# Two summing layers of a graph network: from 16 gathered and 36 dense chunks a turn to 12 and 40

## The chip, the core and the metric

One core of a Trainium2 chip runs the whole program. The metric is the time on the device in microseconds, the median of several runs. The engines named here are PE (matrix products; PEld is its loading of weights), DVE (vector), ACT (activation and copies), POOL (issues the gathers) and SP (issues the other transfers).

## The reference

A graph of 6250 nodes with 128 features and 206250 edges (`src`, `dst`, `edge_weight`), sorted by destination. Layers 1 and 2 are graph convolutions, layer 3 takes a weighted maximum:

```python
h = x @ W.T
deg = segment_sum(ones, dst_a);  dinv = rsqrt(deg)         # self-loops added
out = segment_sum(h[src_a] * (dinv[src_a]*dinv[dst_a])[:, None], dst_a) + b
# L0_gnn: conv(W1), relu, conv(W2);   x = layernorm(x + L0_gnn(x))
# L1_gnn: msg = x[src]*edge_weight; pooled = relu(msg @ pool_w.T + pool_b)
#         aggregate = maximum(segment_max(pooled, dst), 0)
#         out = relu(concat([x, aggregate]) @ final_w.T + final_b)
# x = layernorm(x + L1_gnn(x))
```

The change concerns only the segment sums of the two convolutions (`k = 0` and `k = 1` in the kernel; layer 1 and layer 2 in the text). The third (`k = 2`) is not touched.

## The kernel before

The program is written engine by engine: each engine has its own list of instructions and its own loops, and semaphores order them. Edges are cut into chunks of 128, and 52 chunks (`TURN_CH`) make a turn; 31 turns (`FT`) cover all edges. Since edges are sorted, a chunk touches at most 6 consecutive destinations (`WIN`), so a chunk's result is 6 columns of 128 features. A turn's result is thus 312 columns (`TC`), 96 of them (`PC`) from its first 16 chunks (`POOL_CH`) and 216 (`DC`) from the other 36 (`DENSE_CH`). The two kinds of chunks are worked out differently.

**Gathered chunks.** POOL fetches the 128 source rows of a chunk from a table in HBM by an indirect DMA (`fill`, L743) into the buffer `got`, four chunks (a unit) to a slot, four slots. PE multiplies each chunk's rows by a 128 x 6 matrix that places each edge on its destination (`products`, L1041). A turn has 4 units (`UNITS`), and PE does one behind each of the dense chunks 6, 15, 24 and 33 (`PRODUCTS_AT`). DVE copies the indices a turn ahead (`next_window`, L1440). POOL may refill a slot when the product of the turn before that used it is done.

**Dense chunks.** No row is fetched. All 49 tiles of the table stand in SBUF as three bf16 parts. For each chunk DVE makes two one-hot matrices (L1509, L1511), PE multiplies them to a matrix of counts with 294 columns (6 for each tile; a "build", L1075), and ACT copies it to `counts` as bf16 (L856). Once a turn's counts are there, PE applies them: for each of 49 tiles and 3 parts one matmul with 216 columns moving, 147 a turn, all summed in `bank_a` (`apply`, L1028). They are spread over the next turn's chunks, some four behind each build. The counts depend only on the graph, so layer 1 stores them to HBM (SP, L546), 2.7 MB a turn, and layer 2 only reads them back (`load_counts`, L532, issued when the applies of the turn before are done) and applies them (`reuse`, L1053). Layer 2 has no builds.

**Behind both.** DVE scans the gathered columns (L1470) and then the dense ones (L1477) as one running segmented sum, one scan of each kind a turn. PE turns the columns back (L1067) at chunk 20, ACT copies them, SP stores them to `col_rows`. After the last turn a node stage gathers the last column of each node from `col_rows` (POOL, L735; DVE L1641 takes them up), and makes the next table. The first six of its seven groups are gathered early: the first group waits until the first two slots of `got` are done with in the last turn, the second for all.

Each engine's turns stand in a loop of two turns (`turn_pairs`). POOL's and PE's parts are tied in two places:

```python
def unit(s, h, pair):
    return (h * UNITS + s) % SLOTS, 2 * UNITS // SLOTS * pair + (h * UNITS + s) // SLOTS
...
for s in range(UNITS):
    wait_alone(pool, turned[k], i * UNITS + s - SLOTS + 1)
    fill(unit(s, h, pair)[0], idx_turn[:, h, s * GC:(s + 1) * GC])
```

Of the kernel before, what the change touches and what calls it, by code (L numbers as in the profile page):

```python
# [34 lines left out]
SLOTS = 4  # L35
# [1 line left out]
Z_PART = TILES // 2  # L37
GROUPS = ROUNDS * SLOTS
WIN = 6
POOL_CH = 16  # L40
DENSE_CH = 36
TURN_CH = POOL_CH + DENSE_CH
CELLS = TILES * WIN
CELL_BLOCKS = -(-CELLS // P)
MID = TILES * WIN // 4 * 2
UNITS = POOL_CH // GC
FT = -(-EDGES // (P * TURN_CH))
PC, DC = POOL_CH * WIN, DENSE_CH * WIN
TC = PC + DC
# [6 lines left out]
HEADS = -(-EDGES // GE)  # L56
TG = 7
TURNS = TILES // TG
PRODUCTS_AT = (6, 15, 24, 33)
BLEND = 9  # L60
MIXED = -(-EDGES // GE)
BLENDS = MIXED // (BLEND + 1)
# [18 lines left out]
def program(nc, x, src, dst, edge_weight, w1, b1, w2, b2, pool_w, pool_b, final_w, final_b, out):  # L81
    with ExitStack() as ctx:
        def sb(name, shape, dt=F32):
            return ctx.enter_context(nc.sbuf_tensor(name, shape, dt))
# [28 lines left out]
        def part(shape, dt=F32):  # L113
            n = 1
            for d in shape[1:]:
                n *= d
            w = n * (2 if dt == BF16 else 4) // 4
            v = region[:, taken[0]:taken[0] + w]
            taken[0] += w
            v = v if dt == F32 else v.bitcast(dt)  # L120
            if len(shape) == 3:
                return v.rearrange("p (a b) -> p a b", b=shape[2])
            if len(shape) == 4:
                return v.rearrange("p (a b c) -> p a b c", b=shape[2], c=shape[3])
            return v
# [25 lines left out]
        hot_cell = part([P, 4, CELLS + CELLS % 2], BF16)  # L151
        hot_off = part([P, 2, POOL_CH, WIN])
        col_m = part([P, 2, TC], BF16)
# [75 lines left out]
        idx_win = sb("idx_win", [P, SLOTS, GC], U32)  # L229
        idx_turn = sb("idx_turn", [P, 2, POOL_CH], U32)  # L230
        got = sb("got", [P, SLOTS, GC, F])
# [77 lines left out]
        def sems(name, n):  # L309
            return [sem(f"{name}{k}") for k in range(n)]  # L310
# [5 lines left out]
        turned = sems("turned", 3)  # L316
# [55 lines left out]
        def wait(eng, s, n):  # L372
            if not isinstance(n, int) or n > 0:
                eng.wait_ge(s, n)
# [3 lines left out]
        def wait_alone(eng, s, n):  # L378
            wait(eng, s, n)
            eng.sem_inc(passed[eng.engine], 1)  # L380
# [25 lines left out]
        def turn_pairs(eng, body):  # L406
            for i in range(4):
                body(i, i % 2, i // 2, i < 2)
            with eng.Fori(2, FT // 2) as n:
                body(2 * n, 0, n, False)  # L410
                body(2 * n + 1, 1, n, False)
            body(FT - 1, 0, FT // 2, False)


        def unit(s, h, pair):
            return (h * UNITS + s) % SLOTS, 2 * UNITS // SLOTS * pair + (h * UNITS + s) // SLOTS

# [69 lines left out]
        def _(sp):  # L489
# [40 lines left out]
            for k in range(3):  # L530
# [4 lines left out]
                def short():  # L535
                    m = col_mask.rearrange("c j -> (c j)").rearrange("(a e) -> a e", a=1)

                    def turn(i, h, pair, first):
# [5 lines left out]
                        if k == 0:  # L544
                            sp.wait_ge(kept[k], (i + 1) * DENSE_CH)
                            sp.dma_start(kept_counts[bass.ds(i * P, P), :],  # L546
# [122 lines left out]
        def _(pool):  # L669
# [30 lines left out]
            for k in range(3):  # L700
# [18 lines left out]
                def gather_early():  # L719

                    pool.wait_ge(stored[k][0], 32 * ((FT - LATE + 1) // 2))
                    pool.wait_ge(stored[k][1], 32 * ((FT - LATE) // 2))
                    for i in range(TURNS):
                        h = i % 2
                        if i < 2:
                            pool.wait_ge(turned[k], (FT - 1) * UNITS + (2, UNITS)[i])
                        till = (FT - LATE) * TC
                        if i == TURNS - 1:
                            till = FT * TC
                            for b in range(2):  # L730
                                pool.wait_ge(stored[k][b], 32 * ((FT + 1 - b) // 2))
                        pool.wait_ge(node_win_ready, k * WINDOWS + i + 1)
                        wait_alone(pool, agg_made, i + k * TURNS - 1)
                        for j in range(TG):
                            nc.gpsimd.indirect_dma_start(  # L735
                                node_got[:, h, j, :], None, col_rows[k][0:till, :],
                                bass.IndirectOffsetOnAxis(ap=node_win[:, h, j:j + 1], axis=0))\
                              .then_inc(node_gathered[h], 16)

                def fill(s, window):  # L740

                    for c in range(GC):
                        nc.gpsimd.indirect_dma_start(  # L743
                            got[:, s, c, :], None, table[k][:, :],
                            bass.IndirectOffsetOnAxis(ap=window[:, c:c + 1], axis=0))\
                          .then_inc(gathered[k][s], 16)

                def short():
                    def turn(i, h, pair, first):
                        pool.wait_ge(win_ready[k], i + 1)  # L750
                        for s in range(UNITS):
                            wait_alone(pool, turned[k], i * UNITS + s - SLOTS + 1)
                            fill(unit(s, h, pair)[0], idx_turn[:, h, s * GC:(s + 1) * GC])

                    turn_pairs(pool, turn)
                    gather_early()
# [40 lines left out]
        def _(act):  # L797
# [20 lines left out]
            for k in range(3):  # L818
                def short():
# [27 lines left out]
                    def turn(i, h, pair, first):  # L847
                        if k == 1:
                            keep_rows(i, h, pair)
                            return  # L850
                        for j in range(DENSE_CH):
                            act.wait_ge(built[k], i * DENSE_CH + j + 1)
                            if j == 0:
# [126 lines left out]
        def _(pe):  # L980
# [36 lines left out]
            for k in range(3):  # L1017
                def short():
                    def apply(i, h, n, pieces):

                        if n == 0:
                            pe.wait_ge(kept[k], (i + 1) * DENSE_CH)
                            wait(pe, scanned[k], 2 * (i - 1))
                            pe.wait_ge(parts_done[k], TURNS)
                        lo, hi = TILES * n // pieces, TILES * (n + 1) // pieces
                        for a in range(lo, hi):
                            for q in range(3):
                                mm = nc.tensor.matmul(bank_a[:, h, 0:DC], parts[:, q, a, :],  # L1028
                                                      counts[h][:, a, :], start=(a == 0 and q == 0),
                                                      stop=(a == TILES - 1 and q == 2))  # L1030
                        if n == pieces - 1:
                            mm.then_inc(applied[k], 1)

                    def products(i, h, pair, s):

                        wait(pe, scanned[k], 2 * i - 1)
                        slot, uses = unit(s, h, pair)
                        pe.wait_ge(gathered[k][slot], (uses + 1) * 16 * GC)
                        pe.wait_ge(off_ready[k], i + 1)
                        for c in range(s * GC, (s + 1) * GC):  # L1040
                            mm = nc.tensor.matmul(bank_d[:, 1, c * WIN:(c + 1) * WIN], got[:, slot, c % GC, :],  # L1041
                                                  hot_off[:, h, c, :], start=True, stop=True)
                        mm.then_inc(turned[k], 1)

                    def reuse(i, h, pair, first):
# [4 lines left out]
                        for j in range(DENSE_CH):  # L1050
                            for a in range(TILES * j // DENSE_CH, TILES * (j + 1) // DENSE_CH):
                                for q in range(3):
                                    mm = nc.tensor.matmul(bank_a[:, h, 0:DC], parts[:, q, a, :],  # L1053
                                                          counts[h][:, a, :], start=(a == 0 and q == 0),
                                                          stop=(a == TILES - 1 and q == 2))
                            if j in PRODUCTS_AT:
                                products(i, h, pair, PRODUCTS_AT.index(j))
                            if j == 20 and not (isinstance(i, int) and i == 0):
# [12 lines left out]
                    def turn(i, h, pair, first):  # L1071
                        for j in range(DENSE_CH):
# [4 lines left out]
                            if not (first and h == 0):  # L1077
                                apply(i - 1, 1 - h, j, DENSE_CH)
                            if j in PRODUCTS_AT:
                                products(i, h, pair, PRODUCTS_AT.index(j))  # L1080
                            if j == 20 and not first:
# [145 lines left out]
        def _(dve):  # L1227
# [198 lines left out]
            for k in range(3):  # L1426
# [7 lines left out]
                def short():  # L1434
                    if k == 0:
                        dve.wait_ge(masks_stored, 48)
                    def next_window(i, h):

                        wait_alone(dve, turned[k], (i - 1) * UNITS)
                        nc.vector.tensor_copy(idx_turn[:, h, :], src_t[:, bass.ds(i * TURN_CH, POOL_CH)])\  # L1440
                           .then_inc(win_ready[k], 1)
# [343 lines left out]
```

## Time and profile before

| | us |
|---|---|
| median of 3 runs | 3639.63 (3638.58 to 3640.69) |
| the profiled execution | 3640.16 |
| its span, first to last instruction | 3638.4 |
| layer 1, turns (178 to 890) | 712 |
| node stage of layer 1 (890 to 982) | 92 |
| layer 2, turns (982 to 1608) | 626 |
| node stage of layer 2 (1608 to 1718) | 110 |
| layer 3, groups of edges (1718 to 3540) | 1822 |

Before 178 us lie the preparation of indices and turn 0 of layer 1. Over the whole span PE is busy 86%, POOL 69%, DVE 61% and ACT 36%. Busy time is a mean; what bounds a stage is read from what its engines wait for. An idle gap stands in brackets behind a row of the timeline, with what ended it; "issue" is a gap for which the profile shows no releaser.

### The profile page before, as it was taken

Reading aid. Unit: us, or ns where it says so; the run is one execution under the profiler, and the core shown is the slowest. Engines: PE = TensorE matmul, PEld = TensorE weight load, DVE = VectorE, ACT = ScalarE, POOL = GpSimd, SP = SyncE. Lnnn points to the kernel's source line nnn. Section 1 sums busy time; section 2 is a strip of 40 time slices with the busy share of each in tenths; the row PEclk is TensorE's granted clock in tenths of the full one; section 3 lists DMA queues with packets and bytes.
Section 4 is the critical chain, followed back from the end, with each engine's and each line's share of the span. In section 5 each row is a group of like instructions: output and inputs, shape, how many; then the busy total and the mean of one; then the engine's idle time right before and its main releaser. Section 6 shows DMA issues by size and latency. Waiting matters only on the chain.

```text
span 3638.4 us, 79374 instructions
## 1 busy us (share of the span) xinstructions
PE 3140.1 (86%) x22288; PEld 2261.8 (62%) x22288; DVE 2231.0 (61%) x6415; ACT 1318.6 (36%) x3403; POOL 2524.1 (69%) x2661
## 2 busy tenths in 40 slices
PE   3399999999489999975999999999999999999983
PEld 1188888888488989875455555555555555555543
DVE  5688888886400000028677777777777777777767
ACT  5366666665200000004333333333333333333330
POOL 4566666665477777773777777777777777777765
PEclk9999999999699999987999999999999999999996
DMA  7354555545356555552555555555555555555552
GB/s 204 104 172 165 175 174 175 174 169 176 97 184 211 196 203 187 209 159 58 135 148 145 145 145 147 146 145 147 147 145 147 147 148 144 146 145 146 146 136 71
DMA packets 291048, 560.67 MB, mean 154 GB/s; under 512 B 65717, under 2 KB 178610, under 8 KB 282978
## 3 DMA queue, kind: packets, MB, share of 16 engines
q1 hardware_dynamic: 204082, 376.46, 31.4%
q0 software_dynamic: 86832, 182.82, 20.6%
q8 instruction: 36, 0.59, 0.1%
q14 instruction: 98, 0.80, 0.1%
HBM read 344.93 MB, written 214.10 MB: 154 GB/s over the span
## 4 chain that ended last, share of the span: by engine, by line
PE 61%; issue 10%; DMA 9%; POOL 8%; DVE 7%; ACT 4%; DVEq 1%; ACTq 0%; SPq 0%; POOLq 0%
PE bank_d L1166 22%; PE bank_a L1053 12%; PE bank_a L1028 9%; POOL got L743 7%; DMA got<-table,idx_win 7%; PE bank_d L1041 6%; PE bank_c L1075 4%; PE bank_b L1134 3%; PE bank_a L1142 2%; ACT got L901 2%; PE bank_c L1142 2%; DMA region<-dst_rows,head_idx 1%; DVE region L1511 1%; PE bank_b L1067 1%; DVE scan L1477 1%
## 5 line engine op out<-in xcount | busy, mean ns | idle before, releaser
L743 POOL DMA_INDIRECT got<-table,idx_win x1452 | 1376.6, 948 | 486.7 <-issue 370.3
L1166 PE MATMUL bank_d<-region 128*128 128x512 bf16 x5880 | 1354.9, 384 | 0.0
L743 POOL DMA_INDIRECT got<-table,idx_turn x992 | 945.0, 953 | 466.9 <-issue 309.3
L1166 PEld LDWEIGHTS bank_d<-region 128*128 128x128 bf16 x5880 | 583.0, 99 | 633.6 <-issue 29.8
L1568 DVE TENSOR_SCALAR region<-bank_d 128x512 bf16<-128x512 bf16 x1960 | 704.3, 412 | 55.0 <-PE bank_d L1166 36.0
L901 ACT ACTIVATE got<-got,wgt_t 128x128 f32<-128x128 f32 x1452 | 463.7, 390 | 308.2 <-DMA got<-table,idx_win 307.0
L895 ACT COPY rows<-bank_b 128x512 f32<-128x512 f32 x403 | 235.9, 585 | 829.2 <-PE bank_b L1134 823.8
L1579 DVE TENSOR_TENSOR_SCAN scan<-mask,scan,bank_a 128x512 f32<-128x512 bf16 x241 | 308.1, 1278 | 192.4 <-PE bank_a L1142 192.0
L1511 DVE TENSOR_SCALAR region<-bank_d,cell_t 128x294 bf16<-128x294 bf16 x1116 | 402.8, 361 | 0.0
L1075 PE MATMUL bank_c<-region 128*128 128x294 bf16 x1116 | 326.9, 293 | 60.3 <-DVE region L1511 58.7
L1470 DVE TENSOR_TENSOR_SCAN scan<-region,scan,bank_d 128x96 f32<-128x96 bf16 x60 | 24.8, 414 | 550.9 <-PE bank_d L1041 549.4
L1509 DVE TENSOR_SCALAR region<-bank_d,low_t 128x128 bf16<-128x128 bf16 x1116 | 309.5, 277 | 78.4 <-PE bank_c L1075 63.6
L1041 PE MATMUL bank_d<-region,got 128*128 128x6 f32 x1984 | 252.7, 252 | 53.4 <-issue 48.1
L1028 PE MATMUL bank_a<-region 128*128 128x216 bf16 x2352 | 294.8, 257 | 0.0
L856 ACT CAST region<-bank_c 128x294 bf16<-128x294 f32 x576 | 232.3, 406 | 169.2 <-PE bank_c L1075 160.5
L1041 PEld LDWEIGHTS bank_d<-region,got 128*128 128x128 f32 x1984 | 251.6, 199 | 58.3 <-issue 52.0
L1028 PE MATMUL bank_a<-xin,region 128*128 128x216 bf16 x2205 | 279.7, 256 | 0.0
L1053 PE MATMUL bank_a<-region 128*128 128x216 bf16 x2352 | 254.6, 269 | 14.1 <-DVE region L1667 14.1
L856 ACT CAST xin<-bank_c 128x294 bf16<-128x294 f32 x540 | 218.5, 406 | 121.0 <-PE bank_c L1075 113.2
L842 ACT COPY rows<-bank_b 128x256 f32<-128x256 f32 x62 | 23.3, 375 | 626.3 <-PE bank_b L1067 626.3
L1134 PE MATMUL bank_b<-ident,scan 128*128 128x128 f32 x1612 | 248.3, 278 | 0.5 <-DVE scan L1579 0.5
L1053 PEld LDWEIGHTS bank_a<-region 128*128 128x128 bf16 x2352 | 233.8, 106 | 21.8 <-issue 14.4
(189 smaller groups left out, 3088.8 us busy)
## 6 DMA issues: line engine op xcount, KB each, us to landing
scan_rows<-rows SPq DMA_DIRECT2D x403, 256.0 KB
mask<-max_mask SPq DMA_DIRECT2D x363, 128.0 KB
kept_counts<-region SPq DMA_DIRECT2D x16, 2646.0 KB
region<-kept_counts SPq DMA_DIRECT2D x16, 2646.0 KB
kept_counts<-xin SPq DMA_DIRECT2D x15, 2646.0 KB
xin<-kept_counts SPq DMA_DIRECT2D x15, 2646.0 KB, 10.0
got<-table,idx_win POOLq DMA_INDIRECT x1452
got<-table,idx_turn POOLq DMA_INDIRECT x992
```

What stands on the lines that cost most here:

```text
L743: nc.gpsimd.indirect_dma_start(got[:, s, c, :], None, table[k][:, :], bass.IndirectOffsetOnAxis(ap=window[:, c:c + 1], axis=0))\
L856: nc.scalar.copy(counts[h][:, :, j * WIN:(j + 1) * WIN], build[j % 2].rearrange("p (a l) -> p a l", l=WIN)).then_inc(kept[k], 1)
L901: a = nc.scalar.activation(got[:, q % RING, c, :], got[:, q % RING, c, :], ACT.Copy, scale=wgt_t[:, bass.ds(g * GC + c, 1)])
L1028: mm = nc.tensor.matmul(bank_a[:, h, 0:DC], parts[:, q, a, :], counts[h][:, a, :], start=(a == 0 and q == 0), stop=(a == TILES - 1 and q = ...
L1041: mm = nc.tensor.matmul(bank_d[:, 1, c * WIN:(c + 1) * WIN], got[:, slot, c % GC, :], hot_off[:, h, c, :], start=True, stop=True)
L1053: mm = nc.tensor.matmul(bank_a[:, h, 0:DC], parts[:, q, a, :], counts[h][:, a, :], start=(a == 0 and q == 0), stop=(a == TILES - 1 and q = ...
L1075: nc.tensor.matmul(build[j % 2], hot_low[:, j % 4, :], hot_cell[:, j % 4, 0:CELLS], start=True, stop=True).then_inc(built[k], 1)
L1134: a = nc.tensor.transpose(bank_b[:, b, c * P:(c + 1) * P], scan[:, b, c * P:(c + 1) * P], ident[:, :])
L1166: a = nc.tensor.matmul(pick_bank, parts[:, n, t, :], hot_src[:, t % HOTS, :], start=(t == 0 and n == 0), stop=(t == TILES - 1 and n == 2))
L1509: nc.vector.tensor_scalar(hot_low[:, j % 4, :], iota[:, MID:MID + P], low_t[:, bass.ds(c, 1)], None, ALU.is_equal)
L1511: nc.vector.tensor_scalar(hot_cell[:, j % 4, 0:CELLS], iota, cell_t[:, bass.ds(c, 1)], None, ALU.is_equal).then_inc(hot_ready[k], 1)
L1568: nc.vector.tensor_scalar(hot_src[:, t % HOTS, :], digits, t + 1.0, None, ALU.is_equal)\
```

## The change

A turn keeps 52 chunks and 31 turns. It now has 12 gathered chunks (3 units, 72 columns) and 40 dense ones (240 columns). The products stand behind the dense chunks 8, 21 and 34. Of the four slots the summing layers use three, slot s for unit s of every turn, as before (with 4 units and 4 slots the old formula gave slot s too); POOL's wait before a refill is, as before, for the same unit of the turn before. The number of gathers in a layer falls from 496 to 372, that of builds in layer 1 rises from 1116 to 1240, and that of applying matmuls stays at 4557 a layer, with 240 columns each. The dense scan has 240 columns, the gathered one 72. The counts of a turn grow from 2.71 to 3.01 MB.

```diff
-POOL_CH = 16
-DENSE_CH = 36
+POOL_CH = 12
+DENSE_CH = 40
...
-PRODUCTS_AT = (6, 15, 24, 33)
+PRODUCTS_AT = (8, 21, 34)
...
         def unit(s, h, pair):
-            return (h * UNITS + s) % SLOTS, 2 * UNITS // SLOTS * pair + (h * UNITS + s) // SLOTS
+            return s, 2 * pair + h
...
                         for s in range(UNITS):
-                            wait_alone(pool, turned[k], i * UNITS + s - SLOTS + 1)
+                            wait_alone(pool, turned[k], (i - 1) * UNITS + s + 1)
                             fill(unit(s, h, pair)[0], idx_turn[:, h, s * GC:(s + 1) * GC])
```

## Rows read from the trace of the kernel before

**Rows 1.** The page's first line: the span.
```profile
span 3638.4 us, 79374 instructions
```

**Rows 2.** Busy time by stage: stretch, length, engines' busy us (instructions), clock, DMA share, GB/s.
```profile
178.00:890.00 712.00, 687.58 (x6622) 612.39 (x6620) 579.84 (x2272) 448.76 (x1138) 450.16 (x478) 1.00 0.51 173
890.00:982.00 92.00, 40.15 (x219) 35.47 (x217) 52.73 (x172) 26.48 (x32) 37.41 (x40) 0.66 0.41 131
982.00:1608.00 626.00, 574.48 (x5642) 560.02 (x5642) 41.89 (x124) 15.90 (x61) 472.63 (x501) 0.93 0.55 190
1608.00:1718.00 110.00, 66.12 (x396) 60.02 (x396) 79.01 (x291) 45.80 (x58) 47.66 (x46) 0.74 0.33 91
```

**Rows 3.** DVE's gathered scans: ns min/median/max, first and last start.
```profile
L1470 DVE TENSOR_TENSOR_SCAN scan<-region,scan,bank_d x60: 411/414/416, 202.6 to 1605.7; 128x96 f32<-128x96 bf16 x60
L1470 DVE TENSOR_TENSOR_SCAN scan<-region,bank_d x2: 344/348/352, 177.6 to 1005.3; 128x96 f32<-128x96 bf16 x2
```

**Rows 4.** Layer 2, POOL: its waits in all, and two gathers of the timeline.
```profile
POOL got L743 <- issue: 139.3, 457, 0.3
...
1217.78 0.94 POOL L743 DMA_INDIRECT got<-table,idx_turn  x1 [0.30 <-issue]
1219.03 0.94 POOL L743 DMA_INDIRECT got<-table,idx_turn  x1 [0.31 <-issue]
```

**Rows 5.** Layer 2, PE's timeline in a turn without waits: start, us, instructions merged.
```profile
1076.34 0.97 PE L1041 MATMUL bank_d<-region,got 128*128 128x6 f32 x8
1077.16 3.49 PE L1053 MATMUL bank_a<-region 128*128 128x216 bf16 x36
1080.49 0.97 PE L1041 MATMUL bank_d<-region,got 128*128 128x6 f32 x8
...
1093.57 0.97 PE L1041 MATMUL bank_d<-region,got 128*128 128x6 f32 x8
```

**Rows 6.** Layer 2, PE's timeline where it waited.
```profile
1119.55 1.03 PE L1041 MATMUL bank_d<-region,got 128*128 128x6 f32 x8 [3.85 <-issue]
1120.43 3.61 PE L1053 MATMUL bank_a<-region 128*128 128x216 bf16 x21
```

**Rows 7.** Layer 2, busy time in stretches: during a read of counts, and behind PE's wait.
```profile
1214.00:1222.00 8.00, 8.00 (x88) 8.00 (x86) 0.04 (x1) 0.00 (x0) 6.13 (x7) 1.00 0.98 368
...
1240.00:1244.00 4.00, 4.00 (x27) 3.47 (x27) 0.00 (x0) 0.00 (x0) 2.83 (x3) 0.57 0.22 63
```

**Rows 8.** Layer 1, PE's timeline: two builds with three applies between them.
```profile
511.97 0.29 PE L1075 MATMUL bank_c<-region 128*128 128x294 bf16 x1
...
512.38 0.29 PE L1075 MATMUL bank_c<-region 128*128 128x294 bf16 x1
```

**Rows 9.** Layer 1, DVE's timeline: gathered scans two turns apart.
```profile
484.11 0.41 DVE L1470 TENSOR_TENSOR_SCAN scan<-region,scan,bank_d 128x96 f32<-128x96 bf16 x1
...
531.31 0.41 DVE L1470 TENSOR_TENSOR_SCAN scan<-region,scan,bank_d 128x96 f32<-128x96 bf16 x1
```

**Rows 10.** Layer 1, waits: who for whom, us in all, times, longest.
```profile
DVE region L1483 <- issue: 32.5, 12, 2.9
PE bank_c L1075 <- DVE region L1511: 24.3, 40, 1.2
```

**Rows 11.** Layer 3, PE's timeline: matmuls of 512 columns and what follows them.
```profile
2200.07 3.40 PE L1166 MATMUL bank_d<-region 128*128 128x512 bf16 x15
2203.31 0.60 PE L1142 MATMUL bank_a<-ident,got 128*128 128x128 f32 x4
```

**Rows 12.** Layer 1, turn 0, PE's timeline: the first product.
```profile
136.72 1.87 PE L1041 MATMUL bank_d<-region,got 128*128 128x6 f32 x8 [2.75 <-DMA got<-table,idx_turn]
```

**Rows 13.** Node stage of layer 1, timeline: the reads of counts, and DVE's wait.
```profile
899.40 1.62 SPq L532 DMA_DIRECT2D region<-kept_counts  x1
...
916.17 1.93 DVE L1641 SCALAR_TENSOR_TENSOR agg<-got,has,own 128x128 f32<-128x128 f32 x7 [8.28 <-DMA got<-col_rows,node_win]
```

**Rows 14.** End of layer 2, POOL's timeline: the first node gather.
```profile
1602.28 0.94 POOL L735 DMA_INDIRECT got<-col_rows,node_win  x1 [0.30 <-issue]
```

## Prediction

> **What bounds the kernel now.** I read four views in this order. First the busy time by stage [rows 2]: the change touches the two summing layers and nothing of the third. In the first layer (178 to 890 us) PE is busy 687.6 of 712 us at full clock, POOL 450. In the second (982 to 1608 us) both look loaded (PE 574.5, POOL 472.6 of 626), and the clock is not full (0.93). A mean does not say which ends last, so next come the turn lengths. DVE's scan of the gathered part runs once a turn, 31 times a layer [rows 3]: 177.6 is turn 0 of layer 1, 1005.3 turn 0 of layer 2, 1605.7 its turn 30. Layer 2 therefore takes (1605.7 - 1005.3) / 30 = 20.01 us a turn. Third, POOL's instructions in layer 2: a gather of 128 rows starts every 1.25 us [rows 4] (1217.78 to 1219.03), and 457 of its idle gaps are the fixed 0.3 us step between two gathers, the longest 0.3: inside the layer POOL never stands still. 16 gathers x 1.25 = 20.0 us, the turn to within 0.01. **Layer 2 is bound by POOL.** Fourth, PE in the same stretch: where it doesn't wait, a turn takes 1093.57 - 1076.34 = 17.23 us [rows 5]. Every second turn it stops for 2 to 4 us at the second product (the row shows 3.85), and its next 21 matmuls then take 3.61 us instead of some 2 [rows 6]; the granted clock after such a stop is 0.57, near the lower level of 1.2 GHz [rows 7]. These stops are PE's share of waiting for POOL, not a bound of their own.
>
> Layer 1 is different: PE works nearly through. Two turns take 531.31 - 484.11 = 47.20 us [rows 9], 23.6 a turn, above POOL's 20.0. PE's own work by the prices below is 147 x 0.0925 + 36 x 0.125 + 4 x 0.82 = 21.4 of it; the rest is hand-overs and waits for DVE's one-hot pairs (PE 24.3 us in 40 waits), most of them after DVE's scans and at the loop's jump, where DVE stands still for 2.7 us (32.5 in 12) [rows 10]. **Layer 1 is bound by PE.**
>
> So the change moves work from the engine that bounds layer 2 onto the engine that bounds layer 1. The question is the price on either side.
>
> **Prices of one unit.** Applying counts: 36 matmuls of 216 columns run from 1077.16 to 1080.49, so 92.5 ns each; a product unit (4 chunks, 8 instructions) takes 1077.16 - 1076.34 = 0.82 us [rows 5]. A build with three apply matmuls takes 512.38 - 511.97 = 0.41 us [rows 8], less 3 x 0.0925 = 0.13 for the build of 294 columns; I take 0.125. For 240 columns I need a slope: 15 matmuls of 512 columns take 2203.31 - 2200.07 = 3.24 us [rows 11], 216 ns each. (216 - 92.5) / 296 = 0.417 ns a column, so 240 columns cost 102.5 ns, 10.0 more.
> The Trainium skill ("TensorE: Matmul & The Clock Gate", Back-to-back issue gap) gives N/2.4 + 2.5 ns for an isolated warm matmul, with which these rows agree, but for a stream of load and matmul pairs it gives about 81 ns at 128 columns and 131 ns at 512. By that the slope is 0.13 ns a column and the widening costs a third of what the rows give; it is a rival below.
>
> **Layer 1, per turn.** 147 apply matmuls x 10.0 ns = +1.47 us. 4 more builds x 0.125 = +0.49. One product unit less = -0.82. Sum +1.14. POOL falls to 12 x 1.25 = 15.0 and stays hidden. DVE gains four one-hot pairs: all its busy time over all chunks is 579.8 / 1080 = 0.54 us at most [rows 2], so +2.1 on 19.3 = 21.4 us a turn, 22.8 with half the jump, against a new PE turn of 24.7: covered, with 1.9 us left. If that cover were gone each microsecond over it would cost 30. The scans change only in split (96 + 216 columns against 72 + 240), and the waits at scans and jump, which are in the 23.6, stay. PE spends 4.08 apply matmuls of 92.5 ns beside each build now and 3.68 of 102.5 then: 0.377 us both times, so the race between DVE and PE within a chunk is unchanged. Thirty turns carry both builds and applying: 30 x 1.14 = +34.2. The last apply alone: +1.5. Turn 0 has builds only: four more at about 0.5 us (+2.0), but its first product, which waited 2.75 us for the first gathers [rows 12], now stands two chunks later and finds them landed (about -1.8): +0.2. Layer 1: **+35.9**, bounds +24 (the waits for DVE shrink with 0.4 us a turn) and +54 (they grow by 0.6).
>
> **Between the layers.** The counts of turns 0 and 1 are read back while the node stage waits for its rows: the first of the two is issued at 899.40, DVE's wait for rows ends at 916.17 [rows 13]. That is 5.42 MB (2 x 49 x 216 x 128 x 2 B) in 16.8 us; 240 columns make it 6.02 MB, so 0.60 x 16.8 / 5.42 = **+1.9**, bounds 0 and +3. The stores of counts in layer 1 (3.01 MB in 24 us beside a DMA share of 0.51) stay hidden.
>
> **Layer 2, per turn.** POOL's 20.0 becomes 15.0. PE becomes last: 17.23 + 1.47 - 0.82 = 17.88 us. It builds nothing here. DVE is nearly idle (41.9 us in all). Is POOL's work there in time? A slot is refilled when its product of the turn before is done, so a unit has nearly a turn, 17.9 us, of which the four gathers take 5.0. The latest case is the third slot: its product stands behind chunk 34 of 40, that is behind 126 applies and two products, 126 x 0.1025 + 1.64 + 0.3 for the turning back of rows = 14.9 us into the turn. The refill starts when it is done, 2.2 us before the next turn, ends 2.8 us into it, and shares the DMA engines with the read of the next counts. That read keeps them at 0.98 for 8 us [rows 7], by my estimate from 1.2 us into a turn (when the last applies and their scans are over) to some 10; with 240 columns to 11. The unit is wanted at 14.9: 3.9 us left. The counts are wanted at 17.9. The window of indices is copied a turn ahead and nothing in DVE's queue stands before it that is late. So 30 x (17.88 - 20.01) = **-63.9**; turn 0 I leave at 0 (its first wait is for the same first unit). Bounds -68 (product pauses shorter by the scans) and -46 (a wait of 0.6 us a turn is left). No price is set for the clock: in the new turn nothing stops PE, and 17.23 was measured at full clock.
>
> **Behind layer 2.** The node gathers queue behind POOL's last unit; the first starts at 1602.28 [rows 14], 3.5 us before the last scan at 1605.7. With POOL free, it waits only for the second slot's product, about 7 us before. The third group and later ones depend on DVE, so I take **-3**, bounds -5 and 0.
>
> **Sum.** 35.9 + 1.9 - 63.9 - 3.0 = -29.1 us. The profiled execution took 3640.16 us with a span of 3638.4 [rows 1], 1.8 around it; it stands 0.5 above the median of 3639.63. So 3611.1 for it and 3610.5 us for the median, -0.8%.
>
> **Rivals.**
> A, the forecast: 3610.5, own range 3598 to 3628. For it: 20.0 = 16 x 1.25 and turns of 17.23 where nothing is awaited.
> B, landing takes POOL's place in layer 2. Gathers sent beside the counts' read landed 6 to 7 us late before, and they stopped PE once in two turns [rows 6]. If the read, now larger, held the third slot beyond 14.9 us, PE would stop by 1 to 2 us once a turn or two and lose some more to the clock: 15 x 1.7 = +25, 3636. Against: the 3.9 us above. The skill's page "DMA: Bandwidth & Descriptors" (Issuing engines are not separate DMA queues) says that all issuers' transfers interleave on the same 16 engines; the rows at 0.98 agree that there is little room beside that read. Chance 8%.
> C, slower: DVE becomes the bound of layer 1. The pauses of PE at products are when DVE catches up, and one of four goes while four pairs come. If DVE's pace carries to the path, the chunks cost 4 x 0.54 and the product's saving is not seen: 1.47 + 2.16 = +3.6 a turn instead of 1.14, x 30 = +75, so 3685. It decides from where DVE's 21.4 us plus its standstills pass 24.7. Against: DVE's total above. Chance 6%.
> D, widening is nearly free. PEld is busy 560 of 626 us in layer 2 [rows 2], so the weight load of 128 columns might set the pace and hide 24 more columns: 61 x 1.47 = -90, 3521. By the skill's slope of 0.13 ns it would be 61 x 1.0 = -62, 3549. Against: 92.5 and 216 ns lie on one line through 2.5 ns at 2.4 columns a ns, which a load-bound stream would not give. Chance 3%.
>
> **How the numbers follow.** A 83%, B 8, C 6, D 3. The predicted time is A's. A's bounds all together reach 3640 - 49 = 3591 and 3640 + 11 = 3651; B reaches into that. I set the range to 3597 to 3636, which leaves out C, D and the outer parts of A. Faster by over 0.2% (below 3632.4; 0.2% is about what a measurement of this kernel can tell from no change): A nearly whole, D, a part of B: 0.87. Within 0.2%: 0.05. Slower: C and a little of A and B: 0.08.
>
> **What would show it.** Right: scans of layer 2 at an even 17.9 us with no alternation, its clock at 1.00, POOL idle some 2.9 us a turn waiting for PE's products; layer 1's pair of turns at 49.5 us; 36 apply matmuls in 3.69 us. B shows as PE waiting before products at chunk 34 or 8 and a clock below 1 in layer 2. C shows as more than 40 waits of PE for one-hots and pairs above 51 us. D shows as 36 applies in under 3.5 us. The forecast is wrong on the whole if layer 1 grows by more than 2 us a turn or layer 2's turn stays above 19.

## The result: 3630.8 us, a quarter of one per cent faster

The changed kernel takes 3630.8 us (median of 13 runs, 3619.12 to 3633.96) against 3638.04 of the kernel before (13 runs beside it). The ratio is 0.9975, 95% interval 0.9967 to 0.9983. Forecast were 3610.5 us, or 0.992. The time lies inside the range of 3597 to 3636, but the gain (7 to 9 us, by which of the two medians of the old kernel it is counted) is between a quarter and a third of the 29 us forecast.

### The profile after

Busy time by stage of the changed kernel; the columns are those of [rows 2], the stretches are the same stages:

```profile
178.00:943.00 765.00, 730.07 (x6500) 606.43 (x6500) 630.96 (x2514) 510.86 (x1259) 341.15 (x362) 0.98 0.46 163
943.00:1036.00 93.00, 38.67 (x222) 33.90 (x220) 52.78 (x174) 26.49 (x32) 36.26 (x38) 0.60 0.41 136
1036.00:1599.00 563.00, 559.29 (x5393) 534.48 (x5392) 41.61 (x123) 15.79 (x60) 357.18 (x379) 0.99 0.60 212
1599.00:1709.00 110.00, 66.43 (x399) 60.03 (x397) 78.75 (x290) 45.90 (x58) 46.10 (x43) 0.74 0.32 90
```

Layer 2 has PE busy 559 of 563 us at a clock of 0.99; POOL, which was last before, now has room. Layer 1 has become some 50 us longer, and its clock, 1.00 before, reads 0.98. DVE's gathered scans mark the turns, as in [rows 3]:

```profile
L1470 DVE TENSOR_TENSOR_SCAN scan<-region,scan,bank_d x60: 361/364/366, 204.9 to 1595.8; 128x72 f32<-128x72 bf16 x60
L1470 DVE TENSOR_TENSOR_SCAN scan<-region,bank_d x2: 285/294/304, 178.1 to 1056.9; 128x72 f32<-128x72 bf16 x2
```

From these and the other scans' starts, the difference to the kernel before at five points (us, minus is earlier):

| point | before | after | difference | forecast |
|---|---|---|---|---|
| gathered scan of turn 0, layer 1 | 177.56 | 178.15 | +0.6 | +0.2 |
| gathered scan of turn 30, layer 1 | 883.09 | 935.66 | +52.6 | +34.4 |
| gathered scan of turn 0, layer 2 | 1005.33 | 1056.94 | +51.6 | +37.8 |
| dense scan of turn 30, layer 2 | 1606.60 | 1597.96 | -8.6 | -26.1 |
| end of the span | 3638.4 | 3629.8 | -8.6 | -29.1 |

So 18 of the missing 20 us were lost in layer 1. The lengths of its turns show where. Before, they alternate between 23.0 and 24.2 us; the long one holds the jump of DVE's loop back to its start. Now the one with the jump takes 26.0, and the other 23.8 in some iterations and mostly 25.2 in others. Three scans in DVE's timeline show the slow kind:

```profile
354.17 0.36 DVE L1470 TENSOR_TENSOR_SCAN scan<-region,scan,bank_d 128x72 f32<-128x72 bf16 x1
379.41 0.37 DVE L1470 TENSOR_TENSOR_SCAN scan<-region,scan,bank_d 128x72 f32<-128x72 bf16 x1
405.43 0.36 DVE L1470 TENSOR_TENSOR_SCAN scan<-region,scan,bank_d 128x72 f32<-128x72 bf16 x1
```

379.41 - 354.17 = 25.24 and 405.43 - 379.41 = 26.02. The waits of layer 1 (who for whom, us in all, times, longest), to be held against [rows 10]:

```profile
PE bank_c L1075 <- DVE region L1511: 34.7, 40, 1.9
DVE region L1483 <- issue: 33.2, 12, 2.9
```

DVE's standstill at the jump is what it was (some 2.7 us, 12 times: the loop has 13 iterations and so 12 jumps). PE's waits for pairs are as many as before but grew from 24.3 to 34.7 us. The timelines of both kernels around one jump say why (rows between are left out at the dots). The kernel before:

```profile
526.85 0.97 PE L1041 MATMUL bank_d<-region,got 128*128 128x6 f32 x8
527.68 0.28 PE L1075 MATMUL bank_c<-region 128*128 128x294 bf16 x1
...
528.97 0.26 DVE L1483 TENSOR_TENSOR region<-off_t,iota_f 128x96 f32<-128x96 f32 x1 [2.67 <-issue]
...
529.90 0.30 PE L1075 MATMUL bank_c<-region 128*128 128x294 bf16 x1 [0.98 <-DVE region L1511]
...
532.24 0.30 PE L1075 MATMUL bank_c<-region 128*128 128x294 bf16 x1 [0.46 <-DVE region L1511]
```

The changed kernel:

```profile
347.28 0.96 PE L1041 MATMUL bank_d<-region,got 128*128 128x6 f32 x8
348.10 0.28 PE L1075 MATMUL bank_c<-region 128*128 128x294 bf16 x1
...
348.54 0.28 DVE L1509 TENSOR_SCALAR region<-bank_d,low_t 128x128 bf16<-128x128 bf16 x1 [0.62 <-PE bank_c L1075]
348.84 0.29 PE L1075 MATMUL bank_c<-region 128*128 128x294 bf16 x1
...
351.78 0.23 DVE L1483 TENSOR_TENSOR region<-off_t,iota_f 128x72 f32<-128x72 f32 x1 [2.68 <-issue]
...
352.71 0.30 PE L1075 MATMUL bank_c<-region 128*128 128x294 bf16 x1 [1.63 <-DVE region L1511]
...
355.05 0.43 PE L1075 MATMUL bank_c<-region 128*128 128x294 bf16 x1 [0.71 <-DVE region L1511]
```

DVE may be at most four pairs ahead of PE. It makes the turn's last pair and then stands still for 2.7 us (526.30 to 528.97, and 349.10 to 351.78). In the kernel before, PE has the product of chunk 33 (526.85, 0.83 us) inside that stretch, and with it the pairs in stock keep PE busy until 528.92, 2.6 us after DVE stopped. In the changed kernel the product of chunk 34 is over at 348.10, before DVE has even stopped; DVE's stock was full then and DVE waited 0.62 us for PE (to 348.54), so the product gave it no lead. PE then runs through the pairs in stock without a pause and is out of them at 351.08, 2.0 us after DVE stopped. It stands 1.63 us (0.98 before) and, soon after, 0.71 us (0.46 before). And then the clock: the same stretch of the changed kernel, busy time in stretches (columns as above):

```profile
352.00:356.00 4.00, 2.58 (x17) 1.75 (x18) 3.96 (x16) 1.65 (x4) 1.42 (x2) 0.83 1.12 470
356.00:358.00 2.00, 2.00 (x12) 1.42 (x11) 1.50 (x8) 0.60 (x2) 0.00 (x0) 0.50 1.00 421
358.00:360.00 2.00, 2.00 (x20) 1.73 (x18) 1.91 (x8) 1.48 (x4) 0.00 (x0) 0.98 0.71 252
```

From 356 to 358 the granted clock is 0.50 (1.2 GHz), and PE gets through 12 instructions where it does 20 right after. By my estimate from the rows (0.83 over the 4 us before, 0.50 over these 2), some 3 us of PE's work ran at half clock, which costs 1.5 us: about the 1.4 us by which this turn is longer than 23.8.

### The profile page after: what moved, and what is told of

The parts are those of the page before. It is cut to its first block, busy times and chain, and to the rows that moved or that the text cites. A ratio compares the mean times of both kernels' runs of the same rounds, so it can differ in the third digit from the quotient of the medians.

```text
span 3629.8 us, 79274 instructions
## 1 busy us (share of the span) xinstructions
PE 3158.7 (87%) x21916; PEld 2223.3 (61%) x21916; DVE 2284.4 (63%) x6663; ACT 1379.2 (38%) x3527; POOL 2288.1 (63%) x2413
## 4 chain that ended last, share of the span: by engine, by line
PE 64%; DMA 9%; issue 8%; POOL 7%; DVE 7%; ACT 3%; DVEq 1%; ACTq 0%; SPq 0%; POOLq 0%
PE bank_d L1166 22%; PE bank_a L1053 13%; PE bank_a L1028 12%; DMA got<-table,idx_win 7%; POOL got L743 6%; PE bank_c L1075 5%; PE bank_d L1041 4%; PE bank_b L1134 3%; PE bank_a L1142 2%; ACT got L901 2%; PE bank_c L1142 2%; DMA region<-dst_rows,head_idx 1%; DVE scan L1477 1%; PE bank_b L1067 1%; DVE region L1511 1%
## 5 line engine op out<-in xcount | busy, mean ns | idle before, releaser
L743 POOL DMA_INDIRECT got<-table,idx_turn x744 | 708.9, 953 | 680.2 <-PE bank_d L1041 426.0
L1511 DVE TENSOR_SCALAR region<-bank_d,cell_t 128x294 bf16<-128x294 bf16 x1240 | 448.0, 361 | 1.5
L1075 PE MATMUL bank_c<-region 128*128 128x294 bf16 x1240 | 366.7, 296 | 73.6 <-DVE region L1511 71.9
L1509 DVE TENSOR_SCALAR region<-bank_d,low_t 128x128 bf16<-128x128 bf16 x1240 | 342.7, 276 | 81.9 <-PE bank_c L1075 72.2
L856 ACT CAST region<-bank_c 128x294 bf16<-128x294 f32 x640 | 267.2, 423 | 174.9 <-PE bank_c L1075 164.8
L1028 PE MATMUL bank_a<-region 128*128 128x240 bf16 x2352 | 326.5, 267 | 0.2 <-ACT region L856 0.2
L1028 PE MATMUL bank_a<-xin,region 128*128 128x240 bf16 x2205 | 321.0, 272 | 0.0
L856 ACT CAST xin<-bank_c 128x294 bf16<-128x294 f32 x600 | 250.9, 423 | 103.8 <-PE bank_c L1075 92.4
L1053 PE MATMUL bank_a<-region 128*128 128x240 bf16 x2352 | 257.9, 268 | 14.1 <-DVE region L1667 14.1
L1053 PEld LDWEIGHTS bank_a<-region 128*128 128x128 bf16 x2352 | 232.4, 100 | 27.1 <-issue 14.4
L1028 PEld LDWEIGHTS bank_a<-region 128*128 128x128 bf16 x2352 | 228.6, 98 | 27.8 <-issue 2.9
L1142 PE MATMUL bank_a<-ident,got 128*128 128x128 f32 x968 | 151.8, 280 | 104.5 <-ACT got L901 103.8
L1579 DVE TENSOR_TENSOR_SCAN scan<-mask,scan,bank_c 128x512 f32<-128x512 bf16 x121 | 154.8, 1280 | 137.9 <-PE bank_c L1142 137.9
```

What stands on the lines that cost most here:

```text
L743: nc.gpsimd.indirect_dma_start(got[:, s, c, :], None, table[k][:, :], bass.IndirectOffsetOnAxis(ap=window[:, c:c + 1], axis=0))\
L856: nc.scalar.copy(counts[h][:, :, j * WIN:(j + 1) * WIN], build[j % 2].rearrange("p (a l) -> p a l", l=WIN)).then_inc(kept[k], 1)
L1075: nc.tensor.matmul(build[j % 2], hot_low[:, j % 4, :], hot_cell[:, j % 4, 0:CELLS], start=True, stop=True).then_inc(built[k], 1)
L1509: nc.vector.tensor_scalar(hot_low[:, j % 4, :], iota[:, MID:MID + P], low_t[:, bass.ds(c, 1)], None, ALU.is_equal)
L1511: nc.vector.tensor_scalar(hot_cell[:, j % 4, 0:CELLS], iota, cell_t[:, bass.ds(c, 1)], None, ALU.is_equal).then_inc(hot_ready[k], 1)
L1579: nc.vector.tensor_tensor_scan(scan[:, q % 2, :], mask[:, q % RING, :], turn_bank[q % RING], start_of(g, q % 2), op0, op1).then_inc(scanne ...
```

## The experiments

Two theories on layer 1 were on the table. Theory 1: the **cover of the standstill** is too short, because the last product moved out of it. Theory 2: four more pairs bring **DVE's total** to its limit, and the products' place is of no account.

All ratios below are to the kernel before, run beside each group of experiments: median 3639.95 us beside the first two, the one with eight pairs and the one with 240 columns, 3640.21 beside the other four.

### The last product at chunk 38

```diff
-PRODUCTS_AT = (8, 21, 34)
+PRODUCTS_AT = (8, 21, 38)
```

> The changed kernel with its last product behind dense chunk 38 instead of 34; nothing else. Theory 1 (the cover of DVE's standstill): at the loop's jump in layer 1 DVE stands still for 2.7 us, PE has four one-hot pairs in stock, and before the change the 0.82 us of a product fell among the last four chunks and stretched that stock; at 34 of 40 it no longer does. Moved to 38, PE's wait at the jump falls from 1.63 to some 0.8 us, the clock stays up in layer 1, and the extra 1.4 us in turns behind a jump (25.2 instead of 23.8) goes: 14 x 0.8 + 12 = 23 us off, about 3608. Layer 2 stays at 17.8 a turn. Theory 2 (four more pairs a turn bring DVE to its limit, the place of the product does not matter): no change, 3631. If only the wait shrinks and the clock falls all the same: 3620.

Measured: 3607.03 us (5 runs, 3606.87 to 3608.86), ratio to the kernel before 0.9911 (0.9897 to 0.9924). The timeline at one of its jumps, and the busy time of most of layer 1:

```profile
394.61 0.96 PE L1041 MATMUL bank_d<-region,got 128*128 128x6 f32 x8
...
396.21 0.23 DVE L1483 TENSOR_TENSOR region<-off_t,iota_f 128x72 f32<-128x72 f32 x1 [2.58 <-PE bank_d L1041]
...
397.14 0.30 PE L1075 MATMUL bank_c<-region 128*128 128x294 bf16 x1 [0.82 <-DVE region L1511]
...
399.47 0.30 PE L1075 MATMUL bank_c<-region 128*128 128x294 bf16 x1 [0.71 <-DVE region L1511]
...
178.00:880.00 702.00, 676.97 (x6128) 563.54 (x6129) 597.58 (x2405) 487.28 (x1202) 325.52 (x346) 1.00 0.48 167
```

The product (394.61) lies again inside DVE's standstill (2.58 us, to 396.21; the row names the product as what ended it, but that was over at 395.42). The first wait has halved from 1.63 to 0.82 us (up to 1.06 in other iterations, once 1.35), which is one product's length less; the second is the same 0.71, and why it is 0.46 in the old kernel no run here shows. The turn with the jump takes 25.2 to 25.5 instead of 26.0 (25.75 once), the other 23.8 in all iterations but one, and the granted clock of layer 1 is back at 1.00. One number in the code, and 0.65% of the time. Theory 1 named 3608. Its sum counted 14 jumps; with the 12 that there are it is 12 x 0.8 + 12 = 22 us, and layer 1 became 21.9 us shorter (735.6 us from the gathered scan of turn 0 to that of turn 30, against 757.5). The runs also lie within 2 us of each other, where the changed kernel's spread over 15. That this spread comes from how often the clock fell is likely, but not shown.

### The kernel before, with its last product at 29

```diff
-PRODUCTS_AT = (6, 15, 24, 33)
+PRODUCTS_AT = (6, 15, 24, 29)
```

> The kernel before with its last product behind dense chunk 29 instead of 33. Theory 1: the stock of four pairs covers 0.8 us less of DVE's standstill at the jump, so PE's first wait there grows from 0.98 to some 1.8 us, in 14 iterations: +11 us, and the clock falls behind some jumps as in the changed kernel: up to +12 more. So 3649 to 3661. Layer 2 is bound by POOL and does not move. Theory 2 (the number of dense chunks makes the wait): no change, 3638.

Measured: 3649.04 us (7 runs, 3648.41 to 3652.57), ratio 1.0027 (1.0016 to 1.0038). The same loss can be made in the old kernel, with 36 dense chunks. The turn with the jump grows from 24.2 us to between 25.0 and 25.2, PE's first wait there from 0.98 to 1.8 or more (one is shown), and the waits for pairs in all from 24.3 to 33.9:

```profile
487.08 0.30 PE L1075 MATMUL bank_c<-region 128*128 128x294 bf16 x1 [1.81 <-DVE region L1511]
...
PE bank_c L1075 <- DVE region L1511: 33.9, 38, 2.1
```

Layer 1 grew by 11.5 us (705.5 to 717.0, gathered scan of turn 0 to that of turn 30). The turns behind the jump are 22.9 us and only in three cases 23.6 to 24.0 (the clock reads 0.57 from 294 to 298, behind the first of these jumps), so the clock fell more seldom, though the stops are as long as in the changed kernel; the result is at the lower end of what was expected.

### Eight pairs in stock instead of four

```diff
-        hot_low = part([P, 4, P], BF16)
-        hot_cell = part([P, 4, CELLS + CELLS % 2], BF16)
+        hot_low = part([P, 8, P], BF16)
+        hot_cell = part([P, 8, CELLS + CELLS % 2], BF16)
...
-                            wait(dve, built[k], i * DENSE_CH + j - 3)
+                            wait(dve, built[k], i * DENSE_CH + j - 7)
```

(and `j % 8` for `j % 4` where the pairs are written and read, and room for them; products at 8, 21, 34).

> The changed kernel with eight one-hot pairs in stock instead of four; products stay at 8, 21, 34. Theory 1: eight chunks of 0.50 us cover DVE's 2.7 us at the jump and its 1.1 us of scans, so both of PE's waits there (1.63 and 0.71 us in a loop's first turn, 0.32 in the other) go and the clock stays at 1.00: 14 x 2.6 + 12 = 48 off at most, 3583 to 3595, layer 1's two turns from 49.8 and 51.3 to 47.5. Theory 2 (DVE's total of work a turn is the limit): a deeper stock changes nothing, 3631, with waits of DVE turned into waits of PE elsewhere.

Measured: 3590.91 us (4 runs, 3589.29 to 3594.05), ratio 0.9867 (0.9852 to 0.9882). From turn 3 on every turn of layer 1 now takes 23.8 us; a jump can no longer be told from the scans' starts. What is left of PE's waits for pairs is one of some 0.3 us a turn:

```profile
PE bank_c L1075 <- DVE region L1511: 10.2, 29, 0.8
```

DVE does the same work as in the changed kernel, so its total was no limit. Theory 2 falls.

### Four turns in DVE's loop

```diff
+        def turn_fours(eng, body):
+            for i in range(4):
+                body(i, i % 2, i // 2, i < 2)
+            with eng.Fori(1, FT // 4) as m:
+                for q in range(4):
+                    body(4 * m + q, q % 2, 2 * m + q // 2, False)
+            for i in range(FT // 4 * 4, FT):
+                body(i, i % 2, i // 2, False)
...
-                    turn_pairs(dve, turn)
+                    turn_fours(dve, turn)
```

> The changed kernel with DVE's loop of layer 1 written over four turns instead of two; the other engines' loops keep two. DVE then jumps 6 times instead of 13. If its 2.7 us standstill belongs to the jump, half of the long turns (26.0 us) and of the slow turns behind them go: 7 x 2.2 us and half of 12, so -20 us, 3611, and the profile shows 5 or 6 standstills of DVE at the offsets instead of 12. If it comes from PE's or ACT's jumps or from something done every second turn (the store of counts), there is no change: 3631.

Measured: 3606.72 us (5 runs, 3599.08 to 3611.95), ratio 0.9906 (0.9892 to 0.9919). DVE's standstills in the offsets (L1493 in this kernel) have gone from 12 to 5:

```profile
DVE region L1493 <- issue: 13.9, 5, 3.0
```

The loop of four turns has 6 iterations and so 5 jumps where the loop of two has 12 (the expectation counts 6 and 13). Two turns in four take 26 and some 25.2 us, the other two 23.8, and layer 1 became 21.6 us shorter. The standstill belongs to the jump of DVE's own loop, and the slow turn follows the jump. What DVE does in those 2.7 us the trace does not show.

### The old kernel with 240 columns

```diff
-                                mm = nc.tensor.matmul(bank_a[:, h, 0:DC], parts[:, q, a, :],
-                                                      counts[h][:, a, :], start=(a == 0 and q == 0),
+                                mm = nc.tensor.matmul(bank_a[:, h, 0:width(a)], parts[:, q, a, :],
+                                                      counts_flat[h][:, a * DC:a * DC + width(a)],
+                                                      start=(a == 0 and q == 0),
```

(`width(a)` is `DC + 24`; `counts_flat` has 24 columns more, set to zero; the same edit stands in layer 2's `reuse`.)

> The kernel before (16 gathered, 36 dense chunks), whose applying matmuls take 240 columns instead of 216 in both layers; the last 24 are the neighbouring tile's counts and go to columns of the bank that nobody reads. It prices the widening by itself. By the rows, 147 x 10 ns = 1.47 us a turn in layer 1: 31 x 1.47 = +45.6; in layer 2 PE's turn becomes 18.7, still under POOL's 20.0, so 0 there: 3684. If widening is nearly free: 3638 to 3655. If PE's longer turns keep it from waiting for POOL and the clock from falling in layer 2, nothing changes in time but its granted clock rises from 0.93.

Measured: 3663.92 us (4 runs, 3661.28 to 3667.33), ratio 1.0067 (1.0051 to 1.0082): +24 us instead of +46. The unit price was right, from PE's timeline in its layer 2:

```profile
1208.13 3.85 PE L1057 MATMUL bank_a<-xin,region 128*128 128x240 bf16 x36
1211.82 0.96 PE L1045 MATMUL bank_d<-region,got 128*128 128x6 f32 x8
```

36 matmuls in 3.69 us are 102.5 ns each, against 92.5 [rows 5], so widening is not free. But a turn of layer 1 grows by 0.6 us (23.0 to 23.6) or 0.8 (24.2 to 25.0) and not by 1.47: 23 us in 30 turns where 44 were expected. PE's waits for DVE paid for a part of the missing 21 us: from 178 to 880 us they fell from 24.3 us in 40 to 15.8 in 24, and the wait of 0.46 us in a turn without a jump is gone. A longer matmul gives DVE time. The other 12 us are not put down to anything here; gaps too short to be listed as waits may hold them. In layer 2 the turn stays at 20.06 us and the clock rises from 0.94 to 0.99 (stretch 1080 to 1560) with no gain in time, as expected: where POOL is last, the clock costs nothing.

### The old kernel with 12 gathers a turn

```diff
-                        for s in range(UNITS):
-                            wait_alone(pool, turned[k], i * UNITS + s - SLOTS + 1)
+                        for s in range(UNITS - 1):
+                            wait_alone(pool, turned[k], i * UNITS + s - SLOTS + (2 if s == 2 else 1))
...
-                        slot, uses = unit(s, h, pair)
+                        slot, uses = unit(min(s, 2), h, pair)
```

(This kernel leaves out the gathers of the fourth unit; the fourth product takes the third slot's rows again.)

> The kernel before with 12 gathers a turn instead of 16 and everything else kept: the fourth product takes the rows of the third slot again, so the sums of a quarter of the gathered chunks are not the reference's. It takes POOL's load alone away. If layer 2 is bound by POOL's 16 x 1.25 us, its turn falls from 20.01 to PE's 17.23 and the granted clock there rises to 1.00: -83 us, and layer 1 does not move: about 3556. If the reads of counts hold the gathers up and not POOL's issue, the stops of PE stay and less than half of that comes: over 3600.

Measured: 3558.74 us (4 runs, 3557.34 to 3562.12), ratio 0.9778 (0.9763 to 0.9793). The turns of layer 1 are unchanged (23.0 and 24.2), those of layer 2 take 17.0 and 17.4 in turns, 17.2 in the mean. Busy time in that stretch:

```profile
1000.00:1500.00 500.00, 496.29 (x5209) 494.69 (x5207) 39.14 (x116) 14.75 (x56) 326.69 (x347) 0.99 0.60 212
```

Layer 2 was bound by POOL's gathers, and their relief is worth 76 us in its turns (524.9 us from the first gathered to the last dense scan, against 601.3) while PE gets nothing to do in exchange. The other 5 of the 81 us lie elsewhere, mostly behind the last scan. The run takes a quarter of the gathers' transfers away together with their issue; that it is the issue that bound the layer rests on [rows 4], where POOL waits for nothing.

### The old kernel with six pairs

```diff
-        hot_low = part([P, 4, P], BF16)
-        hot_cell = part([P, 4, CELLS + CELLS % 2], BF16)
+        hot_low = part([P, 6, P], BF16)
+        hot_cell = part([P, 6, CELLS + CELLS % 2], BF16)
...
-                            wait(dve, built[k], i * DENSE_CH + j - 3)
+                            wait(dve, built[k], i * DENSE_CH + j - 5)
```

(and `j % 6` for `j % 4`, and room for the pairs.)

> The kernel before with six one-hot pairs in stock instead of four. It gives layer 1 of before without PE's waits at the jump, so that the change's price in PE's work can be read against the changed kernel with eight pairs (3590.9), where both turns take 23.82 us. Theory 1: PE's waits of 0.98 us at the jump and 0.46 behind the scans shrink or go; the pair of turns falls from 47.2 to 45.8 to 46.4, that is -11 to -20 us, 3619 to 3628; layer 2 is bound by POOL and stays. A turn of 22.9 to 23.2 would put the change's pure price at 0.6 to 0.9 us a turn, 1.14 would ask for 22.7. Theory 2 (DVE's total is the limit): no change, 3639.

Measured: 3624.54 us (5 runs, 3622.24 to 3630.97), ratio 0.996 (0.9946 to 0.9973). Turns of 23.0 and 23.1 us. Held against 23.8 with eight pairs and the split of 12 and 40, the change costs layer 1 some 0.76 us a turn where neither kernel pays for the jump. (The stocks, six and eight, are not the same; both kernels keep a wait of PE behind the scans, 0.46 us here and 0.3 there.)

### Eight pairs, and the scans four pairs later

```diff
-                            elif j == 2:
+                            elif j == 6:
```

(on top of the kernel with eight pairs.)

> The changed kernel with eight pairs in stock (3590.9 by itself), whose scans in layer 1 stand behind pair 6 instead of pair 2. With eight pairs DVE runs so far ahead that at pair 2 it waits for PE's last applies of the turn before (61.7 us in 29 waits, up to 3.3) and PE then waits for pairs (some 0.6 to 0.9 us a turn). At pair 6 that wait of DVE should be gone and PE's with it: -0.5 to -0.8 us a turn, 3567 to 3577. If the waits only move (the turning back of rows at chunk 20, the product at 8): 3588 to 3594.

Measured: 3574.76 us (5 runs, 3571.99 to 3578.22), ratio 0.9821 (0.9808 to 0.9835). Two turns of layer 1 take 46.6 us instead of 47.6, and PE waits for next to nothing there:

```profile
PEld bank_c L1075 <- DVE region L1511: 1.9, 4, 0.9
PE bank_c L1075 <- DVE region L1511: 0.3, 1, 0.3
```

This is the fastest of the kernels run: 1.8% faster than the kernel before and 1.5% faster than the change as it was made.

## Why the prediction was wrong

**What bounds each layer: right.** POOL's 16 x 1.25 us in layer 2, PE in layer 1. The run with 12 gathers alone shows the first, and with it the 17.2 us of PE beneath.

**Layer 2: right, nearly whole.** Forecast 17.88 us a turn at full clock, measured 17.85 (17.65 and 18.04 in turns). PE's timeline of such a turn:

```profile
1208.59 0.96 PE L1041 MATMUL bank_d<-region,got 128*128 128x6 f32 x8
...
1215.16 5.08 PE L1053 MATMUL bank_a<-xin,region 128*128 128x240 bf16 x48
1220.08 0.96 PE L1041 MATMUL bank_d<-region,got 128*128 128x6 f32 x8
```

48 matmuls in 4.92 us are 102.5 ns each, the number of the sum. The layer gave 60.2 us and not 63.9: from turn 0's scan to turn 1's it took 21.4 us, with a gap of PE of 1.65 us before a product (at 1069.87) for which the trace shows no releaser. Behind it no product waited, so the rival of late landings (B) did not come, and neither did the free widening (D). The Trainium skill's "TensorE: Matmul & The Clock Gate" (Back-to-back issue gap) gives 81 ns at 128 columns and 131 ns at 512 for a stream of weight loads and matmuls, by the prediction's estimate 0.13 ns a column. The traces do not agree with it: 92.5, 102.5 and 216 ns at 216, 240 and 512 columns follow the N/2.4 + 2.5 that the same section gives for an isolated matmul, and the measurement decides.

**Layer 1: wrong, and this is the miss.** The step that failed is the sentence "the waits at scans and jump, which are in the 23.6, stay". It counted the waits as a fixed part of the turn, although the prediction had the standstill (2.7 us) and the stock of four pairs in front of it, and moved the product that covered 0.82 us of it from where two chunks follow in the turn to where five do. Per turn with a jump PE's two waits grew from 1.44 to 2.34 us (0.65 of the 0.90 in the first, which the product's place explains), and behind most of these longer stops the clock fell. In the profiled run the eight turns behind a jump that were over 24 us cost 12 us together above 23.8, and the steady pair of turns grew by 49.83 - 47.20 = 2.63 us against 2.28 forecast, 4 us in 12 pairs. 12 + 4 = 16 of the 18; the last 2 lie in the first turns and in the scatter of the long ones. Rival C named DVE, but with the wrong mechanism (its total) and price (+75); the runs with eight pairs and with the product at 38 exclude it. Its signs were no help: PE's waits stayed at 40, as the forecast had it, while seven of twelve pairs of turns passed 51 us, as C had it. The layer's growth (52.6 us at the scan of turn 30, for 34.4) lies near the upper end of the forecast's own bounds of 24 to 54, which stood for growing waits; the central value had put that growth, and the clock, at nothing.

**The sum of unit prices: not additive.** Of 1.47 + 0.49 - 0.82 = 1.14 a turn the widening's 10 ns a matmul and the product's 0.82 us were measured again as they stand; the build's 0.125 no run priced by itself. But the turn without a jump grew by only 0.83 (0.76 with the deeper stocks). Of the widening alone only 0.6 to 0.8 of 1.47 us came through, as waits for DVE shrank; that this is what happened in the changed kernel too is likely, but there the wait in such a turn fell only from 0.46 to 0.33 us. This error worked against the first and hid part of it: by luck the miss was 18 us and not more.

**Between the layers: the term came, the sum did not.** DVE's wait there ends 17.91 us after the take-up before it, and not 16.12: +1.8 for +1.9. But from the last gathered scan of layer 1 in the table to the first of layer 2 it took 121.3 us and not 122.2, where +3.4 was forecast: the fourth to seventh node groups came 1.5 us quicker, and from the last of them to turn 0's scan it took 2.3 us less. No run took these apart, and over all ten traces the same stretch takes 119.6 to 123.8 us.

**Behind layer 2: -3 did not come.** The first node gather did go out earlier, 7.1 us before the last dense scan instead of 4.3, and the first group was taken up 3.6 us earlier against it. But the groups behind were not: the third was taken up 28.5 us after that scan, 28.2 before. What holds them no run tried. Nor can 3 us be told here from one trace on each side: from the last dense scan to the end of the span, work that all these kernels share, it took 2025.2 to 2031.8 us over the ten traces, and 2031.8 in both kernels compared here.

**Where the clock was left out.** "No price is set for the clock" was said of layer 2, and holds there. Layer 1, at 1.00, was not asked at all, though [rows 6, 7] showed what a stop of 2 to 4 us does. The clock cost 12 us here, about as much as the growth of the waits behind which it fell (24.3 to 34.7 us). The Trainium skill, in the same page's section "HAM oscillation — how this bites in real kernels", tells of a kernel whose bursts of matmuls stand between DMA waits of some 3 to 5 us and which drops to the lower clock at every one of them. The row at 0.50 agrees in kind, but the stops here were shorter: 1.63 and 0.71 us, with 1.6 us of work between them.

## What to carry to other kernels

Where one engine stands still at a fixed place (a loop's jump) and another lives from a short stock, everything the second engine does inside that stretch is cover, and moving it is a change of its own with a price. Before moving an operation by position, ask what it hid where it stood, and put pauses of the consuming engine into the standstills of the producing one. And a wait that is part of a measured turn is no constant: it shrinks when the consumer's work grows and grows when its pauses move.

## What the runs showed that was not expected

- A stop of 0.8 to 1.1 us and one of 0.7 us, 1.6 us of work apart, left the clock at 1.00 behind 11 of 12 jumps (the one exception had a first stop of 1.35 us); 1.6 to 2.0 and 0.7 us took it to 0.50 behind 8 of 12 in the changed kernel, and behind 5 of 5 in the kernel with four turns in DVE's loop. Half of the 22 us that layer 1 loses or gains between the kernels of 3631 and 3607 is this. The length of the stops alone does not settle it: in the old kernel with its last product at 29 they were as long (1.8 to 2.1 and 0.46 us), and the clock fell behind 3 of 12. What decides it is not shown here.
- ACT's copy of a count matrix (128 x 294, L856) took 406 ns with 216 columns a tile in the target and 422 to 424 ns with 240, in the changed kernel and in the one with eight pairs alike; with wide matmuls but 216 columns in the target it stayed at 406. Its shortest was 403 or 404 ns everywhere:

```profile
L856 ACT CAST region<-bank_c x640: 403/424/447, 124.1 to 934.2; 128x294 bf16<-128x294 f32 x160
```

The width of a tile in the target, and with it the stride of the writes, is what differs in the copy itself; no run varied it alone. It set no turn here that the rows show: ACT's own waits are for PE's builds.
